# First attention of a two-layer block: the row maximum moves from a GpSimd subtraction into the bias of the exponential

**Profiler page.** The page is one execution under the profiler, slowest core; times in us unless marked ns, Lnnn a source line. Parts: engine busy times, 40 slices in busy tenths (PEclk is TensorE's granted clock), DMA queues, the critical chain, the costliest instruction groups (busy, mean ns, idle before and its releaser), DMA issues. The chain is left out here.

```text
span 918.2 us, 19072 instructions
## 1 busy us (share of the span) xinstructions
PE 831.0 (90%) x6491; PEld 721.2 (79%) x6491; DVE 639.6 (70%) x1643; ACT 433.0 (47%) x877; POOL 420.5 (46%) x453
## 2 busy tenths in 40 slices
PE   5899999999999999999999777994889999908996
PEld 5788898888889888888987655773779889907885
DVE  3667777767776776777676723778488788506996
ACT  3564464546445545545554413332155655405663
POOL 0365555455555545555554611004314666523665
PEclk9999999999999999999999976996599999957999
DMA  6101101101110110011011015110345455335652
GB/s 242 48 2 53 41 12 53 46 12 47 51 40 11 51 51 22 29 51 40 11 35 36 13 34 217 38 38 1 93 142 135 130 152 108 40 60 156 194 171 91
DMA packets 50709, 64.28 MB, mean 70 GB/s; under 512 B 9953, under 2 KB 47202, under 8 KB 48994
## 3 DMA queue, kind: packets, MB, share of 16 engines
q1 hardware_dynamic: 44514, 55.22, 18.4%
q0 software_dynamic: 6144, 8.39, 5.4%
HBM read 46.81 MB, written 16.79 MB: 69 GB/s over the span
## 5 line engine op out<-in xcount | busy, mean ns | idle before, releaser
L511 POOL TENSOR_TENSOR a_prob<-a_prob,a_negmax 128x480 f32<-128x480 f32 x128 | 123.5, 986 | 193.1 <-DVE a_negmax L630 193.1
L519 POOL TENSOR_TENSOR a_prob<-a_prob,a_rden 128x480 f32<-128x480 f32 x128 | 124.9, 997 | 2.0 <-DVE a_rden L640 2.0
L544 DVE TENSOR_TENSOR a_otl<-ap_pv,a_oth 128x512 fp32r<-128x512 f32 x64 | 44.2, 691 | 88.1 <-ACT a_oth L459 88.1
L466 ACT ACTIVATE a_prob<-a_prob 128x480 f32<-128x480 f32 x128 | 74.0, 602 | 55.6 <-POOL a_prob L511 55.6
L451 ACT COPY a_pt<-ap_t 120x512 f32<-120x512 f32 x128 | 69.3, 589 | 51.1 <-PE ap_t L370 51.1
L357 PEld LDWEIGHTS ap_sim<-a_kt,a_qt 64*128 64x128 f32 x1024 | 62.3, 188 | 24.5 <-issue 24.2
L621 DVE TENSOR_TENSOR a_prob<-ap_sim,a_bias 128x480 f32<-128x480 f32 x128 | 77.6, 647 | 3.3 <-PE ap_sim L357 3.3
L267 PE MATMUL ap_job<-a_xnh,a_wqhi 128*128 128x256 f32 x256 | 76.8, 300 | 2.6 <-DVE a_wqlo L544 1.9
L370 PE MATMUL ap_t<-ident,a_prob 128*120 128x128 f32 x512 | 71.8, 283 | 6.5 <-POOL a_prob L519 6.5
L630 DVE TENSOR_REDUCE a_negmax<-a_prob 128x4 f32<-128x480 f32 x128 | 76.9, 642 | 0.0
L357 PE MATMUL ap_sim<-a_kt,a_qt 64*128 64x120 f32 x1024 | 74.1, 284 | 0.0
(11 more groups left out here) (254 smaller groups left out, 2144.7 us busy)
## 6 DMA issues: line engine op xcount, KB each, us to landing
expert_raw<-in_we SPq DMA_DIRECT2D x8, 1536.0 KB, 7.2
a_xin<-in_x SPq DMA_DIRECT2D x16, 256.0 KB, 2.9
a_xres<-in_x SPq DMA_DIRECT2D x16, 256.0 KB, 2.7
x<-a_x SPq DMA_DIRECT2D x16, 256.0 KB, 3.2
xn<-a_xn SPq DMA_DIRECT2D x16, 256.0 KB, 2.2
l_x<-x SPq DMA_DIRECT2D x16, 256.0 KB, 3.0
l_xr<-x SPq DMA_DIRECT2D x16, 256.0 KB, 2.7
out<-l_res SPq DMA_DIRECT2D x16, 256.0 KB, 2.2
```

What stands on the lines that cost most here:

```text
L466: nc.scalar.activation(ap, ap, ACT.Exp, scale=DH ** -0.5).then_inc(exped, 1)
L511: nc.gpsimd.tensor_tensor(ap, ap, negmax[g % 2][:, odd, :].unsqueeze(2).to_broadcast([P, TT * 2, J]), ALU.add).then_inc(shifted, 1)
L519: nc.gpsimd.tensor_tensor(ap, ap, rden[g % 2][:, odd, :].unsqueeze(2).to_broadcast([P, TT * 2, J]), ALU.mult).then_inc(normed, 1)
```

**Timings so far.**

| what | value |
|---|---|
| median of 3 runs | 921.0 us (919.63 to 921.41) |
| profiled execution, its own time | 920.05 us |
| span of its profile | 918.2 us |
| PE busy in the span | 831.0 us (90%) |
| DVE busy | 639.6 us (70%) |
| ACT busy | 433.0 us (47%) |
| POOL busy | 420.5 us (46%) |
| POOL subtraction (L511), 128 of 128x480 | 123.5 us, 986 ns each |
| ACT exponential (L466), 128 of 128x480 | 74.0 us, 602 ns each |

**Reference program.**

```python
q = layernorm(x) @ Wq.T                      # per head: 256 x 64
k, v = split(context @ Wkv.T)                # per head: 120 x 64
sim = einsum('bhid,bhjd->bhij', q, k) * 64 ** -0.5      # 256 x 120 per head
attn = softmax(where(mask, sim, -max), axis=-1)
x = x + einsum('bhij,bhjd->bhid', attn, v) @ Wout.T + b_out
# then: mixture of 8 experts, second attention, feed-forward with tanh
```

**Change tried.** The exponential of a group of heads is taken in eight operations of 128x120, one for each block of rows and head, each with the negated and scaled maximum of its rows as bias. VectorE makes these biases for a whole group in one operation on 128x8. The subtraction on GpSimd goes, and the semaphore `shifted` now counts groups and is raised by VectorE.

```diff
+        offset = [sb(f"offset{n}", [P, 2, TT * 2]) for n in range(2)]
...
             def exps(b, g):
                 n = nth(b, g)
+                act.wait_ge(shifted, n + 1)
                 for odd in range(2):
-                    act.wait_ge(shifted, 2 * n + odd + 1)
-                    ap = prob[g % 4][:, odd, :, :]
-                    nc.scalar.activation(ap, ap, ACT.Exp, scale=DH ** -0.5).then_inc(exped, 1)
+                    for a in range(TT * 2):
+                        ap = prob[g % 4][:, odd, a, :]
+                        last = nc.scalar.activation(ap, ap, ACT.Exp, scale=DH ** -0.5, bias=offset[g % 2][:, odd, a:a + 1])
+                    last.then_inc(exped, 1)
...
-            def shift(b, g):
-                n = nth(b, g)
-                for odd in range(2):
-                    pool.wait_ge(maxed, 2 * n + odd + 1)
-                    ap = prob[g % 4][:, odd, :, :]
-                    nc.gpsimd.tensor_tensor(ap, ap, negmax[g % 2][:, odd, :].unsqueeze(2).to_broadcast([P, TT * 2, J]),
-                                            ALU.add).then_inc(shifted, 1)
-
...
                     (b, g1), _ = groups(beta, g)
-                    if b.real():
-                        shift(b, g1)
...
                     dve.wait_ge(biased, 2 * n + odd + 1)
-                    if b.at_least(1) or g >= 2:
-                        dve.wait_ge(shifted, 2 * (n - 2) + odd + 1)
                     nc.vector.tensor_reduce(negmax[g % 2][:, odd, :], prob[g % 4][:, odd, :, :], AX.X, ALU.max,
                                             negate=True).then_inc(maxed, 1)
+                dve.wait_ge(maxed, 2 * n + 2)
+                if b.at_least(1) or g >= 2:
+                    dve.wait_ge(exped, 2 * n - 2)
+                nc.vector.tensor_scalar(offset[g % 2][:, :, :], negmax[g % 2][:, :, :], DH ** -0.5, None, ALU.mult).then_inc(shifted, 1)
```

**Predicted.** The prediction took TensorE as the bound, busy 100 of 100 us. To 921 us it added 8 to 9 us over 15 sequences and 1 us for filling and draining, giving about 930.5 us, range 917 to 946.

**Outcome.** New time over old: 1.018, so slower.

The changed kernel takes 937.36 us (median of 4 runs, 935.43 to 938.29) against 920.51 us before: the ratio is 1.018, with a 95% interval of 1.016 to 1.020, so 16.9 us slower. The profiled execution has a span of 936.4 us against 918.2.

What follows compares the result with a forecast made beforehand.

Steps and rivals of the forecast that it cites:

- TensorE is the bound, and GpSimd's subtractions come off an engine with room: Where the change acts, TensorE is busy 100 of 100 us, GpSimd 51; removing about 2 us a group pays little.
- Eight exponentials take about 2.3 us, ScalarE rises to about 67%: Per group, eight 128x120 exponentials with bias replace two taking 1.1 us; ScalarE gains 1.2 us, still fitting on average.
- The cast of a_oth comes 0.95 us later, and the k projection waits 0.5 to 0.6 us for a_xnl once per sequence: At the turn between sequences, late exponentials delay a_oth, then a_xnl on VectorE; TensorE loses 0.5 to 0.6 us.
- the 9.5 us of the whole sum: Total predicted slowdown: 8 to 9 us over 15 sequences plus 1 us for filling and draining, added to 921.
- 8 to 9: TensorE's loss of about 0.5 to 0.6 us once per sequence, taken over 15 sequences, in us.
- Elsewhere the lag of two groups hides the delay: Away from the turn of a sequence, the two-group lag was claimed to keep the delay from costing TensorE time.
- Filling and draining cost about 1 us: Filling and draining of the pipeline were claimed to add 1 us to the loss over 15 sequences.
- The direction: Whole kernel: slower was given chance 0.70, the same 0.17, faster 0.13.
- the likeliest time, 930.5: Whole kernel: about 930.5 us predicted, from 921 plus 9.5, in a range of 917 to 946.

**Why the prediction came out as it did.**

The main cause: the change made the exponentials of a group last 2.39 us instead of 1.10 on ScalarE, which works in order. In the last group of each sequence they stand ahead of a_oth, the cast of the attention output, which so came 0.96 us later. VectorE needs a_oth first, then works through a_xnl (a part of the next sequence's normalised input) and the row sums; TensorE waits for a_xnl in the second half of its k projection and, through the row sums and GpSimd's normalisation, at the transposes. With neither the subtraction nor VectorE's new operation, the eight exponentials with a bias cost 9.9 us of the 16.9; with two put back in the last group alone of that kernel, the time was that of before (ratio 1.0002). The new operation on VectorE cost the other 7 us behind the late ScalarE, but with two short exponentials in the changed kernel only 3.5 us were left.

With the eight exponentials put into the kernel before, subtraction kept, the kernel took 16.1 us more. That this is so near 16.9 is in part luck: there the exponentials wait for a subtraction that the change removes.

Point by point:

- *TensorE is the bound, and GpSimd's subtractions come off an engine with room.* Right for the kernel as it was: without the subtractions, and with the last group's exponentials short, the time was that of before. But once ScalarE is late the subtraction is in the way: with eight exponentials and the subtraction kept, the excess was 16.1 us, and the exponentials behind the first scores of a sequence started 6.40 us after these; with the maximum as bias, no subtraction and no operation on the biases, it was 9.9 us, and they started after 5.89. These two differ also in how ScalarE waits, so the 6 us are not shown to be the subtraction's alone.
- *Eight exponentials take about 2.3 us, ScalarE rises to about 67%.* Measured 2.39 us and 65%.
- *The cast of a_oth comes 0.95 us later, and the k projection waits 0.5 to 0.6 us for a_xnl once per sequence.* Measured 0.96 us later, and a wait of 0.59 us that makes the first group of a sequence 0.63 us longer. Without VectorE's extra operation this was the only wait left in the steady part. The kernel then took 9.9 us more than before, next to the 9.5 us of the whole sum, but this closeness is partly luck: in the trace of that run the first attention was 12.0 us longer, 7.8 of them in twelve steady sequences and 4.2 in the others. (Fifteen times 0.5 to 0.6 is 7.5 to 9 us, where the prediction has 8 to 9.)
- *Elsewhere the lag of two groups hides the delay*, that is, TensorE transposes a group's exponentials only two groups after its scores. This step failed. The change adds an operation on 128x8 to VectorE, between the maxima and the row sums, and the prediction gave it no price; it lasts 0.17 us on an engine that is 74% busy. It and the wait for both maxima put the row sums 0.31 us later, on top of 0.68 us from the late a_xnl. The normalisation on GpSimd waits for those sums, and the transposes on TensorE for the normalisation: the second and third groups of a sequence together got 0.48 us longer. Taking the operation away ended both waits and brought the excess from 16.9 to 9.9 us. The lag had almost no room left: with short exponentials the 0.31 us alone made a wait of 0.25 to 0.40 us in every sequence.
- *Filling and draining cost about 1 us.* Too small: the second and third sequences are each 1.5 us longer, against 1.1 in the steady part, and from the first scores of the last sequence to those of its last group it takes 22.66 us instead of 20.41.

The direction was right, and 937.4 us lies in the range of 917 to 946, but by the width of that range: the likeliest time, 930.5, held one of the two waits, and its sum of 9.5 us was little more than half of the 16.9. A further run warns against adding such waits as if each stood alone: when VectorE made a_xnl before the mask addition, the wait for a_xnl went, but the transposes then waited 1.03 and 0.46 us, and the kernel took 943.0 us, more than the change itself. Both waits hang on the late a_oth, the second also on VectorE's new operation, and TensorE's earlier stop had hidden part of the later; the new order also put the row sums another 0.45 us later.

**What to carry to other kernels.**

Where an engine works in order, what counts is not its busy share but what stands behind the longer work at the tightest point: three groups of four bore 1.3 us more on ScalarE without a measurable loss (ratio 1.0002), and the fourth cost 9.9 us. Follow a delay to every reader down the list and price small operations in it too: one of 0.17 us, with its wait, cost 7 us here behind the late ScalarE, and 3.5 us without it. Removing one wait of a late chain may only move it, as the order of VectorE that took away the wait for a_xnl and made 937.4 us into 943.0; shortening the chain at its source, the last group's exponentials, ended the wait.

**What the runs showed of the hardware.**

An exponential of 128x120 lasts 383 ns with a bias column (the changed kernel) and 292 ns without (the kernel before with eight exponentials a group and no column). Eight in a row take 2.39 and 1.65 us, so one hands over after 0.287 us ((2.39 less 0.383) over 7) or 0.194 ((1.65 less 0.292) over 7). The column costs 0.09 us an operation. With eight exponentials a group in the kernel before, it made the difference between 16.1 and 2.3 us of the whole kernel. The Trainium skill's page ScalarE: Activation LUTs, section What ACT_TABLE_LOAD costs, gives 280 ns and 0.833 ns an element with a bias pointer, 186 ns with immediates, and an overlap of about 93 ns; as an estimate that is 380 and 286 ns for 120 elements, and the trace agrees.
